# Three reorderings in a fused Mamba, gate and attention kernel: first transfers, ScalarE's order, and shifted scores begun on half the maxima

### What is the reference?

```python
def mamba_block(x):                       # _L0_attn_a_ref, cut
    h = layernorm(x)                      # ln1
    xi, z = split(rmsnorm(h) @ in_proj_w)
    xc = silu(causal_conv4(xi) + conv_b)
    dbc = xc @ x_proj_w                   # 64 for delta, 16 for B, 16 for C
    delta = softplus(dbc[..., :64] @ dt_proj_w + dt_proj_b)
    # scan over 512 tokens, 256 channels x 16 states
    #   h = exp(delta * A) * h + delta * xc * B;   y = sum_n h * C
    y = (y + D_param * xc) * silu(z)
    x = x + h_of_ln1 + y @ out_proj_w
    return x + relu(layernorm(x) @ ffn_w1 + b1) @ ffn_w2 + b2

def gate(x):                              # _L0_ffn_ref, cut; steps over the 8 sequences
    c = sigmoid(xt @ wf.T + c @ uf.T + bf) * c + sigmoid(xt @ wi.T + c @ ui.T + bi) * tanh(xt @ wc.T + c @ uc.T + bc)
    return tanh(x @ wo.T + c_final @ uo.T + bo)

def attention(x):                         # _L0_attn_b_ref, cut; 16 heads of 16
    att = softmax((x_h @ w_att_val) @ x_h.T / sqrt(16))
    return (att @ (x @ wv_w.T + wv_b)) @ out_w.T + out_b

x = x + mamba_block(layernorm(x))
x = x + gate(layernorm(x))
x = x + attention(layernorm(x))
x = x + gate(layernorm(x))
```

### What does the change do?

1. First transfers (`sp_first`): uh and uo get a semaphore of their own and stay where they were; the other weights (w1, w2, wx, wo) and the third x tile are issued after the first step sizes, B and C, and the second B/C load goes behind the step-size loads. VectorE's wait before scaling uh and uo is on the new semaphore.
2. ScalarE's order in the first phase (`act_first`): `gate_i(.., 0)` behind `back_apply`; two of the first four relus one unit earlier; `mid_delta` one unit earlier.
3. Second phase: the maxima of unit 0 are turned and sent in two halves of 16 columns, and the programs of all engines walk one list of steps, in which the last 16 steps of p = -1 alternate with the first 16 of p = 0. The scores use four banks for the first 32 instead of 44 score products.

The loops `for p .. for s` of VectorE, ScalarE and TensorE become `for p, s in STEPS` with the same body, one level less deep; that part of the diff is left out.

```diff
@@ sp_first
             def more_weights():
                 e.dma_start(w1, kn(t_in["w1"])).then_inc(w_ffn, 16)
                 e.dma_start(w2, kn(t_in["w2"])).then_inc(w_ffn, 16)
-                e.dma_start(uh, kn(t_in["uh"])).then_inc(w_gate, 16)
-                e.dma_start(uo, kn(t_in["uo"])).then_inc(w_gate, 16)
                 e.dma_start(wx, kn(t_in["wx"])).then_inc(w_gate, 16)
                 e.dma_start(wo, kn(t_in["wo"])).then_inc(w_gate, 16)
...
                 e.dma_start(rows_of(xh_dram[0]), x_front).then_inc(xh_sent[0], 16)
-                more_weights()
-                e.wait_ge(xh_sent[0], 16)
-                e.dma_start(x_front, x_tile(2)).then_inc(x_in[0], 16)
+                e.dma_start(uh, kn(t_in["uh"])).then_inc(w_state, 16)
+                e.dma_start(uo, kn(t_in["uo"])).then_inc(w_state, 16)
                 ring_out(e, "xp", 0, 0)
                 e.dma_start(bc_dram[0], dbc[RANK:NR, :]).then_inc(bc_sent[0], 16)
-                bc_load(0, 0)
-                bc_load(0, 1)
...
                 e.dma_start(dd_first[:, 1], dd_out[:, 1]).then_inc(dd_sent, 16)
+                bc_load(0, 0)
                 for j in range(4):
                     dd_load(0, j)
+                bc_load(0, 1)
+                e.wait_ge(xh_sent[0], 16)
+                e.dma_start(x_front, x_tile(2)).then_inc(x_in[0], 16)
                 e.wait_ge(xh_ok, 2)
                 e.dma_start(rows_of(xh_dram[1]), x_back).then_inc(xh_sent[1], 16)
+                more_weights()
@@ act_first
-                    if u == 3 and gate:
-                        gate_i(i - 2, 0)
                     if u == 3 and back:
                         back_apply(i - 1)
                     if u == 3 and gate:
+                        gate_i(i - 2, 0)
                         gate_i(i - 2, 1)
...
+                    if u == 6 and back:
+                        back_relu(i - 1, 0)
+                        back_relu(i - 1, 1)
                     if u == 7 and back:
-                        for c in range(4):
-                            back_relu(i - 1, c)
-                    if u == 8 and mid:
+                        back_relu(i - 1, 2)
+                        back_relu(i - 1, 3)
+                    if u == 7 and mid:
                         for f in range(NF):
                             mid_delta(i + 1, f)
@@ second phase
-        NFOUR = 44
+        HALF = NSC // 2
+        STEPS = [(p, s) for p in range(-4, -1) for s in range(NSC)] + [(-1, s) for s in range(HALF)]
+        STEPS += [(p, s + (HALF if p < 0 else 0)) for s in range(HALF) for p in (-1, 0)] + [(0, s) for s in range(HALF, NSC)]
+        STEPS += [(p, s) for p in range(1, NU) for s in range(NSC)]
+        NFOUR = 32
@@ sp_second
+                if p == -1:
+                    e.wait_ge(first_nm, 1)
+                    e.dma_start(max_dram[0][:, 0:HALF].rearrange("c r t -> r c t"), nm_parts[0:HALF]).then_inc(first_sent, 16)
+                    e.wait_ge(first_sent, 16)
+                    e.dma_start(qp[0][NROW:NROW + 3, 0:HU // 2, :],
+                                max_dram[0][:, 0:HALF].rearrange("c (h r) t -> c h (r t)", h=HU // 2)).then_inc(nm_first, 16)
@@ dve_second
+            def minus_half(c):
+
+                if c == 0:
+                    e.wait_ge(max_pe, used.n + 1)
+                    used.up(e.tensor_scalar(nm[0:HALF, :], score_bank(used.n)[0:HALF, 0:P], -1.0, None, ALU.mult))
+                    e.wait_ge(used.sem, used.n)
+                else:
+                    e.wait_ge(own.sem, own.n)
+                    own.up(e.tensor_tensor(nm[0:HALF, :], nm[0:HALF, :], nm_parts[0:HALF, c - 1, :], ALU.subtract))
+                    e.wait_ge(own.sem, own.n)
+                ins = e.tensor_copy(nm_parts[0:HALF, c, :], nm[0:HALF, :])
...
+                if s in (2, 3, 4) and p == -1:
+                    minus_half(s - 2)
@@ pe_second
+            def max_turn_half():
+
+                e.wait_ge(max_dve, max(HALF, score_free(used.n)))
+                used.up(e.transpose(score_bank(used.n)[0:HALF, 0:P], mx[0][:, 0:HALF], ident))
...
             def shifted(u, s):
...
-                if s == 0:
+                if n == 0:
+                    e.wait_ge(nm_first, 16)
+                if s == (HALF if u == 0 else 0):
                     e.wait_ge(nm_in[u % 3], 16 * (u // 3 + 1))
...
+                if s == 2 and p == -1:
+                    max_turn_half()
```

More of the change, by code:

```diff
@@ L288, in build @@
         second.close()
-        w_small, w_mamba, w_ffn, w_gate, w_att = (sem(f"w_{n}") for n in ("small", "mamba", "ffn", "gate", "att"))
+        w_small, w_mamba, w_ffn, w_state, w_gate, w_att = (sem(f"w_{n}") for n in ("small", "mamba", "ffn", "state", "gate", "att"))
         dve_own, act_own, pool_own = sem("dve_own"), sem("act_own"), sem("pool_own")
@@ L316, in build @@
         max_pe, max_dve, nm_ok, nm_sent, nm_in = sem("max_pe"), sem("max_dve"), sem("nm_ok"), sem("nm_sent"), [sem(f"nm_in{i}") for i in range(3)]
+        first_nm, first_sent, nm_first = sem("first_nm"), sem("first_sent"), sem("nm_first")
         st_pe, exp_ok, pv_pe, ot_ok = (sem(n) for n in ("st_pe", "exp_ok", "pv_pe", "ot_ok"))
@@ L643, in dve_first @@
             first_sum(1)
-            e.wait_ge(w_gate, 64)
+            e.wait_ge(w_state, 32)
             e.tensor_scalar(uh, uh, 0.5, None, ALU.mult).then_inc(set_gate, 1)
@@ L1156, in gate_xwo @@
                 if b == 0:
-                    e.wait_ge(w_gate, 64)
+                    e.wait_ge(w_gate, 32)
                 ring_out(e, "gturn", b, 1)
@@ L1383, in sp_second @@
                         e.wait_ge(nm_in[(u - 2) % 3], 16 * ((u - 2) // 3 + 1))
-                    e.dma_start(max_dram[u % 2].rearrange("c r t -> r c t"), nm_parts[0:NSC]).then_inc(nm_sent, 16)
+                    if u == 2:
+                        e.wait_ge(nm_first, 16)
+                    low = HALF if u == 0 else 0
+                    e.dma_start(max_dram[u % 2][:, low:NSC].rearrange("c r t -> r c t"), nm_parts[low:NSC]).then_inc(nm_sent, 16)
                     e.wait_ge(nm_sent, 16 * (u + 1))
@@ L1387, in sp_second @@
                         e.wait_ge(st_pe, NSC * (u - 2))
-                    e.dma_start(qp[u % 3][NROW:NROW + 3, :, :],
-                                max_dram[u % 2].rearrange("c (h r) t -> c h (r t)", h=HU)).then_inc(nm_in[u % 3], 16)
+                    e.dma_start(qp[u % 3][NROW:NROW + 3, low // NT:HU, :], max_dram[u % 2][:, low:NSC].rearrange(
+                        "c (h r) t -> c h (r t)", r=NT)).then_inc(nm_in[u % 3], 16)
                 if odd and b + 2 < NB:
@@ L1466, in minus_part @@
                     ins.then_inc(nm_ok, 1)
+                else:
+                    own.up(ins)
+            def minus_half(c):
[3 more added lines that the diff above has]
+                    e.wait_ge(used.sem, used.n)
+                else:
+                    e.wait_ge(own.sem, own.n)
+                    own.up(e.tensor_tensor(nm[0:HALF, :], nm[0:HALF, :], nm_parts[0:HALF, c - 1, :], ALU.subtract))
+                    e.wait_ge(own.sem, own.n)
+                ins = e.tensor_copy(nm_parts[0:HALF, c, :], nm[0:HALF, :])
+                if c == 2:
+                    ins.then_inc(first_nm, 1)
                 else:
@@ L1587, in gate_state @@
                 e.scalar_tensor_tensor(c_state[:, f, :], feat(H3)[:, f, :], 0.5, feat(H0)[:, f, :], ALU.mult, ALU.add).then_inc(c2_new, 1)
-            for p in range(-4, NU):
+            for p, s in STEPS:
                 b, odd = p // 2, p % 2
                 end, front, gate, out_, val = 0 <= p - 1 < NU, b + 2 < NB, 0 <= b - 1 < NB, 0 <= b - 1 < NB, 0 <= b + 1 < NB
[L1592 to L1643, removed]
@@ new lines, in dve_second @@
+                if scores_at(p, s):
+                    top(p, s)
+                if s == 0 and p == -3:
+                    first_free()
+                if s in (0, 1) and odd and front:
+                    front_apply(b + 2, s)
+                if s == 0 and not odd and 0 <= b - 2 < NB:
+                    gate_keep(b - 2, 0)
+                if s == 3 and end:
+                    values_out(p - 1, 1)
+                if s in (6, 7) and end:
+                    divide(p - 1, s - 6)
+                if s == 8 and not odd and 0 <= b - 2 < NB:
+                    gate_keep(b - 2, 1)
@@ new lines, in dve_second @@
+                if s in (9, 10) and not odd and 0 <= b - 2 < NB:
+                    gate_state(b - 2, s - 9)
+                if s in (13, 15) and not odd and gate:
+                    x3_add(b - 1, (s - 13) // 2)
+                if s in (14, 16) and not odd and gate:
+                    x3_stats(b - 1, (s - 14) // 2)
+                if s in (2, 3, 4) and p == -1:
+                    minus_half(s - 2)
+                if s == 17 and 0 <= p + 1 < NU:
+                    minus(p + 1)
+                if s == 17 and not odd and gate:
+                    spread_end(1, g_var)
@@ new lines, in dve_second @@
```

(173 more changed lines are left out.)

### What did one profiled run look like?

One profiled execution on the slowest core, in us unless ns is written; L12 is line 12 of the kernel. 1 busy time (PEld: TensorE's weight loads), 2 busy tenths in 40 slices (PEclk: granted clock), 3 DMA queues, 4 the chain that ended last, 5 costly groups with the idle time before them and its releaser, 6 DMA issues.

```text
span 1545.7 us, 17326 instructions
## 1 busy us (share of the span) xinstructions
PE 1370.3 (89%) x5574; PEld 665.7 (43%) x5574; DVE 1130.0 (73%) x1814; ACT 858.3 (56%) x1488; POOL 645.9 (42%) x387
## 2 busy tenths in 40 slices
PE   6426899999999998999857989999999999999998
PEld 2103445545454635465432334443545444444444
DVE  4689888988988887960169778686868777776335
ACT  6566767676758573622213565656565656555633
POOL 2496978695959585830324121313131212100000
PEclk9657999999999999999966999999999999999999
DMA  6533343434251515111165333323143332330045
GB/s 207 197 137 122 129 145 129 136 110 151 83 192 54 194 50 184 55 41 31 38 149 124 70 83 84 83 63 101 46 104 77 89 76 63 77 70 2 29 142 171
DMA packets 93802, 158.04 MB, mean 102 GB/s; under 512 B 8608, under 2 KB 74720, under 8 KB 90592
## 3 DMA queue, kind: packets, MB, share of 16 engines
q1 hardware_dynamic: 93712, 156.94, 35.0%
HBM read 110.91 MB, written 46.01 MB: 102 GB/s over the span
## 4 chain that ended last, share of the span: by engine, by line
PE 57%; DVE 17%; issue 11%; POOL 7%; ACT 4%; DMA 3%; SPq 0%; POOLq 0%; ACTq 0%; DVEq 0%
PE psum L1068 20%; PE psum L2053 8%; PE psum L1987 7%; PE psum L1961 6%; PE psum L1976 5%; DVE mx L1450 5%; DVE psum L566 4%; PE psum L1931 4%; PE psum L1120 2%; POOL hb L1001 2%; PE psum L1093 1%; DVE hb L569 1%; DVE middle L549 1%; POOL x_back L1012 1%; ACT psum L792 1%
## 5 line engine op out<-in xcount | busy, mean ns | idle before, releaser
L1450 DVE TENSOR_REDUCE mx<-psum 128x1 f32<-128x512 f32 x512 | 344.1, 686 | 154.0 <-PE psum L1961 152.9
L1701 ACT ACTIVATE pw<-psum 128x512 f32<-128x512 f32 x512 | 302.1, 598 | 275.9 <-PE psum L1976 272.7
L1001 POOL TENSOR_TENSOR hb<-ddb,bcb 128x1024 f32<-128x1024 f32 x127 | 296.5, 2356 | 77.9 <-DVE middle L549 54.2
L566 DVE TENSOR_TENSOR_SCAN psum<-psum,hb 128x512 f32<-128x512 f32 x224 | 261.6, 1214 | 30.9 <-ACT psum L792 21.9
L1961 PE MATMUL psum<-kp,qp 96*128 96x512 bf16 x512 | 203.7, 403 | 31.7 <-DVE mx L1450 21.8
L792 ACT ACTIVATE psum<-ddb,A_neg 128x512 f32<-128x512 f32 x256 | 165.4, 682 | 100.5 <-DVE hb L569 78.7
L1976 PE MATMUL psum<-qp,kp 99*128 99x512 bf16 x512 | 197.2, 387 | 5.0 <-ACT pw L1701 4.3
L1869 POOL TENSOR_TENSOR rstd<-rstd,neg_half 128x4 f32<-128x4 f32 x16 | 16.3, 1017 | 414.2 <-DVE rstd L1435 414.2
L569 DVE TENSOR_TENSOR hb<-psum,bcb 128x1024 f32<-128x1024 f32 x112 | 137.2, 1225 | 3.9
L1068 PE MATMUL psum<-back,w 128*128 128x512 f32 x256 | 117.7, 605 | 17.3 <-ACT back L816 9.9
L1987 PE MATMUL psum<-pw,v_sb 128*32 128x512 f32 x1024 | 125.9, 609 | 0.5 <-ACT pw L1701 0.5
(11 more groups left out here) (214 smaller groups left out, 2091.0 us busy)
## 6 DMA issues: line engine op xcount, KB each, us to landing
ddb<-dd SPq DMA_DIRECT2D x64, 512.0 KB, 6.8
bcb<-bc SPq DMA_DIRECT2D x32, 512.0 KB, 6.3
parts<-parts_sb SPq DMA_DIRECT2D x96, 128.0 KB
qp<-parts SPq DMA_DIRECT2D x32, 256.0 KB, 7.7
dd<-dd_out SPq DMA_DIRECT2D x7, 1024.0 KB, 4.7
kp<-parts SPq DMA_DIRECT2D x16, 384.0 KB, 4.6
x_back<-x_dram SPq DMA_DIRECT2D x9, 512.0 KB, 7.4
xh_back<-xh SPq DMA_DIRECT2D x8, 512.0 KB, 3.7
```

What stands on the lines that cost most here:

```text
L566: e.tensor_tensor_scan(to[:, g, :], a[:, g, :], h[:, g, :], 0.0, ALU.mult, ALU.add).then_inc(scan_ok, 1)
L1001: e.tensor_tensor(hb[n % NHB], ddb[k % NSLOT][:, 1:2, :].to_broadcast([P, 2, L]), bcb[q][:, 0, :, :], ALU.mult).then_inc(bx_ok, 2 if n == ...
L1450: used.up(e.tensor_reduce(mx[u % 2][:, n:n + 1], score_bank(used.n), AXIS.X, ALU.max))
L1701: e.activation(pw[n % NPW], bank(5 + n % 2), ACT.Exp, scale=HD ** -0.5).then_inc(exp_ok, 1)
```

### How fast was the old version?

| | before |
|---|---|
| time, median of 3 | 1546.99 us |
| profiled execution's time | 1547.51 us |
| its span | 1545.7 us |
| TensorE busy | 1370.3 us (89%) |
| VectorE busy | 1130.0 us (73%) |
| ScalarE busy | 858.3 us (56%) |
| GpSimd busy | 645.9 us (42%) |
| mean granted TensorE clock | 0.947 of full |
| chain that ended last | PE 57%, DVE 17%, issue 11%, POOL 7%, ACT 4%, DMA 3% |

### Did it help?

Run time went down by 1.1%.

The changed kernel takes 1530.14 us (median of 4, 1528.35 to 1532.00) against 1547.88 us for the kernel before beside it (median of 4): a ratio of 0.9888, 95% interval 0.9867 to 0.9909, so 17.7 us less. The total is the one forecast (1530 us); its terms are not.

What follows compares the result with a forecast made beforehand. Limits: the chain of small transfers until the first scan, TensorE's period (about 82 us) in the first phase, VectorE's 25 us in the second-phase stretch. Gains 6 + 10 + 1 = 17 us gave 1530 us, range 1517 to 1543.

Steps and rivals of the forecast that it cites:

- the transfers give 6 us, all of it at the end: Start, until the first scan: first step sizes' store needs about 3 us, not 8.86; 6 us off (4 to 9), all kept.
- ScalarE's order can remove at most the 13.3 us of waits; I take 10: First phase, steady part: TensorE's waits for relus (8.3 us) and step sizes (5.0 us) shrink; 10 us gained.
- the interleaved stretch needs 25 us on VectorE instead of 29.4, gain 1 us: Second phase, first maximum after the turn to the values: 25 us on VectorE against 29.4; gain 1 us (0 to 3).
- The way to the other side that was named: First phase: ScalarE waiting for TensorE delays the scan's decays, costing 28 us over seven periods, about 1558 us; slower: 0.06.

### Why the total was right and two of its terms were not

**Main cause.** The time fell because ScalarE now gives TensorE two results one decay earlier in each period of the first phase. That edit alone took the kernel from 1547.14 to 1530.13 us, 17.0 us and nearly as much as the whole change; the period, set by TensorE, went from 81.65 to 78.71 us in five periods, 14.7 us of the 17.0. The first transfers gave another 6.4 us alone, and the second-phase edit took about as much back: without it the other two make 1521.87 us.

**Step "the transfers give 6 us, all of it at the end": right in amount, wrong in part of its reason.** The first product of the scan starts at 45.08 instead of 51.20 us, and with the transfers alone the kernel takes 6.4 us less. The prediction had the store of the first step sizes slow (8.86 us) because it ran beside the weights and the next x tile. These had landed by 35.7 us, and the store was issued at 38.54: it stood behind four loads of B and C and ran beside those. What ran beside the weights was the store of B and C, for which these loads waited (4.38 us, and 1.6 with the new order). Issued at 34.04 us, ahead of the B and C loads, the store took 2.7 us, near the 3 that the prediction gave it; the first broadcast load behind it grew from 3.76 to 7.94 us. No run moved the weights alone or the B and C loads alone, so the share of each is open.

**Step "ScalarE's order can remove at most the 13.3 us of waits; I take 10": right in mechanism, too small.** Per period TensorE waited 1.62 us for a relu, 1.01 for the step sizes and 0.35 for the norm of the back part, together 2.98; the period fell by 2.94. Hardly anything came back as a new wait (0.1 us a period), so the discount from 13.3 to 10 had no reason in the rows, and the norm's 0.35 us had been left out. What the rows did not say is that the two larger waits are gates one behind the other, each opened by a ScalarE result that stood behind a decay (the factor exp(delta * A) of the scan) waiting for the scan. With only the relus moved, the wait for the step sizes rose from 1.0 to 2.9 us a period, the steady period stayed at 81.65 us, and the kernel took 3.8 us longer. With only the step sizes moved the period was 80.38 us and the kernel took 5.9 us less. So -2.1 us is what the two halves give one by one, and -17.0 us what they give together with the small move of the gate's tanh. That move had no run of its own; each of the two larger waits also left when only its own result was moved, so what is left for the move to explain is the norm's 0.35 us a period, 1.7 us in five (an estimate from these waits).

The remaining 2 us or so of the 17.0 lie in the second phase, which this edit doesn't touch. There the later course fell so that a small VectorE subtraction no longer met a GpSimd operation (0.27 instead of 2.12 us, and no 2.30 us wait of TensorE behind it). That is a coincidence of phase, read from traces and not tried by itself; it is also in the traces with the second-phase edit, and not in those with the transfers alone.

**Step "the interleaved stretch needs 25 us on VectorE instead of 29.4, gain 1 us": wrong, it costs 6.5 us.** The whole change without its second-phase part takes 1521.87 us, 0.42% less than with it. The term that failed is the length of the stretch from the maxima before the turn to TensorE's products with the values at step 18. It took 32.5 us. The 25 us themselves were short: VectorE has 37 maxima there, not 32, and was busy for 26.5 of the 29.4 us before (25.7 in the changed kernel), so 2.9 us were all there was to win. In the changed kernel VectorE waited 3.20 us for scores behind a group of values products that took 3.64 us instead of 1.85, and 2.08 us for the first score of unit 2, whose fetch landed late. The first wait was missed because the values were priced with a row at the higher clock level, while the 0.43 us of the other products was a row at the lower: from 812 to 829 us the granted clock was 0.50 (the lower of the levels 1.2 and 2.4 GHz), and the interleaving put the values into that stretch. The second was missed because the interleaving was looked at on TensorE and VectorE only. It also changes ScalarE's program: the last casts of the next entry's queries, which ScalarE did while it had nothing else to do, now stand behind exponentials that wait for shifted scores (the second products, from which the maxima have been taken off). GpSimd got the last part 6.75 us after it was free, finished it at 41.9 us after the first score instead of 32.8 before the change, and the stores and the fetch came out behind the score that needs them. The rest is the half turn itself, whose 2.6 us the prediction had as 2; 1.8 of them are one small cast of VectorE that took 2.02 us beside a GpSimd operation instead of 0.21. These causes inside the 6.5 us are read from the trace; the half turn, the interleaving and the shorter time on four banks had no runs of their own.

The deeper fault is that VectorE had hardly a gap between the first score and the first shifted one: in the kernel before it was busy for 35.2 of 36.9 us there. Starting the shifted scores 11.2 us earlier moves TensorE's work to where TensorE had idle time, but the values can't end before VectorE's maxima that now lie between; a lead on the engine that is not the limit is no gain.

**The way to the other side that was named.** The prediction had also named a loss: ScalarE, waiting in order for TensorE's products, would delay decays that the scan needs. With the relus alone it did, and the first two full periods took 4.7 us more than two steady ones; with the whole change no period shows it.

**The sum.** 6 + 10 + 1 gave 17; it was 6.4 + 17.0 + 2 (both together a little more than their sum) less 6 to 8 for the second phase. Two errors of opposite sign cancelled, so the total of 1530 us was right by luck.

### What carries over to other kernels?

Before a slow transfer is put down to the loads issued ahead of it, look at when these landed and at what the issuing engine was waiting for. When an engine that sets the period waits for two results in turn, add the waits up and move both: opening the first gate alone turned 1.6 us of wait into 1.9 us more at the second. Before interleaving two stretches of a program, walk through every engine's order, not only those that the interleaving is for; an engine that idled there was doing the next stage's work early, and its work is queued now. A start that comes earlier on one engine is worth what the engine that ends last in the stretch can make of it.

### What did the runs show of the hardware?

A small VectorE operation on SBUF that began while GpSimd was in an operation on tensors in SBUF ended just behind it: a subtraction of 32 x 128 f32 took 2.12 us beside a GpSimd operation of 2.12 us that had begun 0.13 us before, and 0.27 us alone; a cast 16 x 128 took 2.02 us in the same way, against 0.21 us. VectorE's maxima from PSUM were not lengthened: in the changed kernel one at 882.30 us took 0.67 us under a GpSimd operation from 882.22 to 884.37. The Trainium skill's page "SBUF — State Buffer", section "Who interferes with whom", states that a VectorE instruction with two SBUF inputs contends with a GpSimd instruction that reads SBUF, and one in a two-port mode, which a cast can be in, with GpSimd as well; that the first to issue holds the ports that both share for its whole instruction while the other waits; and that on this chip reductions never take part. By that rule the collision costs the rest of the GpSimd operation, and the traces agree, with 2.12 us against 0.27.

TensorE's clock: in the changed kernel the granted clock was 1.00 from 805.5 to 812.1 us, 0.50 from 812.3 to 829.2, although TensorE was busy for 15.84 of these 16.9 us, 1.00 up to 836.0, 0.50 from 836.2 to 842.8 and 1.00 from 843 to 877. A group of values products cost 3.64 us in the first stretch at 0.50 and 3.28 at the second, and 1.85 us in the stretch from 843 us on. Up to 802 us the engine had made scores at VectorE's pace, with waits of up to 1.8 us for its maxima; then it worked without such a wait, and the clock rose at 805; from 808 on the waits for maxima were back, 0.2 to 0.7 us each, and the clock fell at 812. At 836 it fell while TensorE stood in a wait of 1.96 us for the fetch of unit 2.
